# The hats of a deformable convolution: relus of ScalarE replaced by a clamp and direct high halves on VectorE and GpSimd

## What was changed

Groups 0 and 1 (VectorE): the high halves are written straight from the distances as min(d, 2048) - 2048, and a second operation writes the same clamp in float32 for the 64 rows of the low halves only, into a new tile. Groups 2 to 4 (GpSimd): the relu of ScalarE is gone; GpSimd makes the high halves with min and subtract straight from the distances, then the clamp of the 64 low rows, then the two low halves as before. GpSimd now waits for the distances, not for the relus.

```diff
+        CLAMPED = sb("CLAMPED", [P, 2, TAPS_IN_BANK * L])
...
             def high_halves(c):
                 t = taps_of(c)
-                pool.tensor_scalar(HS[:, t.start:t.stop, :], AB[:, c % 3, :].rearrange("p (t n) -> p t n", n=L), 1.0, 1.0,
-                                   ALU.mult, ALU.mult).then_inc(hi_ready, TAPS_IN_BANK)
+                pool.tensor_scalar(HS[:, t.start:t.stop, :], AB[:, c % 3, :].rearrange("p (t n) -> p t n", n=L), HATS, HATS,
+                                   ALU.min, ALU.subtract).then_inc(hi_ready, TAPS_IN_BANK)
+                pool.wait_ge(hi_ready, t.stop)
+                pool.tensor_scalar(CLAMPED[HALF:P, c % 2, :], AB[HALF:P, c % 3, :], HATS, HATS, ALU.min, ALU.subtract)\
+                    .then_inc(minus_hat, 1)
 
             def low_half(c, t):
                 n = (t - taps_of(c).start) * L
-                pool.wait_ge(hi_ready, taps_of(c).stop)
-                pool.tensor_tensor(HS[HALF:P, t, :], AB[HALF:P, c % 3, n:n + L], HS[HALF:P, t, :], ALU.subtract)\
+                pool.wait_ge(minus_hat, c + 1)
+                pool.tensor_tensor(HS[HALF:P, t, :], CLAMPED[HALF:P, c % 2, n:n + L], HS[HALF:P, t, :], ALU.subtract)\
                     .then_inc(lo_ready, 1)
...
                 pool.wait_ge(lo_ready, t.start)
-                pool.wait_ge(hat_ready, c - 1)
+                pool.wait_ge(abs_ready, c + 1)
                 high_halves(c)
...
-            def whole_hats(c):
-
-                act.wait_ge(abs_ready, c + 1)
-                act.activation(AB[:, c % 3, :], AB[:, c % 3, :], ACT.Relu, bias=col(HATCOL), scale=-1.0)\
-                    .then_inc(hat_ready, 1)
...
             distances(2)
-            whole_hats(2)
             keep_x(1)
...
             keep_x(3)
-            whole_hats(3)
             keep_x(4)
             distances(4)
-            whole_hats(4)
             keep_x(5)
...
                 dve.wait_ge(abs_ready, c + 1)
-                dve.tensor_scalar(AB[:, c, 0:n], AB[:, c, 0:n], HATS, HATS, ALU.min, ALU.subtract).then_inc(minus_hat, 1)
+                dve.tensor_scalar(HS[:, t.start:t.stop, :], part, HATS, HATS, ALU.min, ALU.subtract).then_inc(hi_ready, len(t))
+                dve.tensor_scalar(CLAMPED[HALF:P, c % 2, 0:n], AB[HALF:P, c, 0:n], HATS, HATS, ALU.min, ALU.subtract).then_inc(minus_hat, 1)
                 dve.wait_ge(minus_hat, c + 1)
-                dve.tensor_copy(HS[:, t.start:t.stop, :], part).then_inc(hi_ready, len(t))
                 dve.wait_ge(hi_ready, t.stop)
-                dve.tensor_tensor(HS[HALF:P, t.start:t.start + 1, :], part[HALF:P, 0:1], HS[HALF:P, t.start:t.start + 1, :],
+                dve.tensor_tensor(HS[HALF:P, t.start:t.start + 1, :], CLAMPED[HALF:P, c % 2:c % 2 + 1, 0:L], HS[HALF:P, t.start:t.start + 1, :],
                                   ALU.subtract).then_inc(lo_ready, 1)
```

More of the change, by code:

```diff
@@ L192, in build @@
             "ld_first ld_defw ld_cols ld_early ld_selph ld_selph_rest ld_selxy ld_dtw ld_wide ld_small ld_selbc ld_att ld_fold ld_stepb")
-        (bn_ve, bn_sd, bn_ready, off_done, py_ready, pyc_ready, pyh_ready, z_done, z_ready, z_last, zl_ready, selp_done, abs_ready, hat_ready, minus_hat,
+        (bn_ve, bn_sd, bn_ready, off_done, py_ready, pyc_ready, pyh_ready, z_done, z_ready, z_last, zl_ready, selp_done, abs_ready, minus_hat,
          hi_ready, lo_ready, xhat_done, wx_ready, yhat_done, m_ready, gather_done, yg_ready, wdt_done,
          wdt_ready, x1_ready, x1q_ready, rows_zero, ysc_ready, ld_convx, bc_first, bc_mid0) = sems(
-            "bn_ve bn_sd bn_ready off_done py_ready pyc_ready pyh_ready z_done z_ready z_last zl_ready selp_done abs_ready hat_ready minus_hat hi_ready lo_ready "
+            "bn_ve bn_sd bn_ready off_done py_ready pyc_ready pyh_ready z_done z_ready z_last zl_ready selp_done abs_ready minus_hat hi_ready lo_ready "
             "xhat_done wx_ready yhat_done m_ready gather_done yg_ready wdt_done wdt_ready x1_ready x1q_ready rows_zero ysc_ready ld_convx bc_first bc_mid0")
```

## The program it belongs to

```python
py = dy + ky + hh          # sampling rows, one per tap and pixel; px likewise
px = dx + kx + ww
sampled = _bilinear_gather(x, py, px)      # four corners, weights (1-wy)(1-wx), ...
y = jnp.einsum('ncphw,ocp->nohw', sampled, deform_w.reshape(COUT, CIN, P))
```

## Baseline

| | before |
|---|---|
| time, median of 3 | 77.05 us |
| the profiled execution's own time | 77.01 us |
| its span on the slowest core | 75.2 us |
| spans of the 8 cores | 74.6 to 75.2 us |
| PE / DVE / ACT / POOL busy | 66.9 / 56.5 / 49.3 / 24.8 us |

### Its profile

The page is one execution under the profiler, slowest core; times in us unless marked ns, Lnnn a source line. Parts: engine busy times, 40 slices in busy tenths (PEclk is TensorE's granted clock), DMA queues, the critical chain, the costliest instruction groups (busy, mean ns, idle before and its releaser), DMA issues.

```text
span 75.2 us, 1314 instructions; the slowest of 8 cores (74.6 to 75.2 us)
## 1 busy us (share of the span) xinstructions
PE 66.9 (89%) x436; PEld 43.6 (58%) x436; DVE 56.5 (75%) x108; ACT 49.3 (66%) x102; POOL 24.8 (33%) x49
## 2 busy tenths in 40 slices
PE   5999698889999999996999979979999998997940
PEld 2355476445463587764785738758875774755510
DVE  4407797897898195989999999999996288268720
ACT  1562899989832718999899994969940468229500
POOL 7930026488998403080000023134312005003200
PEclk9999999999999999999999999999999999999998
DMA  1879999950000000044440000000000000000001
GB/s 11 230 156 288 305 255 179 215 80 0 0 0 0 4 9 0 0 94 108 105 105 10 0 0 0 0 4 0 9 0 0 0 0 0 0 0 0 0 0 35
DMA packets 2902, 4.14 MB, mean 55 GB/s; under 512 B 880, under 2 KB 2448, under 8 KB 2768
## 3 DMA queue, kind: packets, MB, share of 16 engines
q1 hardware_dynamic: 2704, 4.00, 23.2%
q10 hardware_dynamic: 192, 0.06, 0.3%
HBM read 3.21 MB, written 0.07 MB: 44 GB/s over the span
## 4 chain that ended last, share of the span: by engine, by line
PE 58%; DVE 12%; issue 12%; ACT 10%; POOL 3%; POOLq 1%; DVEq 0%
PE PSUM L636 7%; PE PSUM L512 6%; PE PSUM L433 5%; DVE HST L1149 5%; PE PSUM L485 4%; PE PSUM L838 3%; PE PSUM L476 3%; PE PSUM L792 3%; PE PSUM L614 3%; PE PSUM L820 3%; PE PSUM L596 2%; DVE MN L1192 2%; PE PSUM L446 2%; PE PSUM L830 2%; DVE HC L1160 2%
## 5 line engine op out<-in xcount | busy, mean ns | idle before, releaser
L1149 DVE TENSOR_TENSOR_SCAN HST<-DA,DBX 128x512 f32<-128x512 f32 x10 | 12.4, 1236 | 0.5 <-ACT DA L949 0.3
L1083 DVE TENSOR_TENSOR MB<-PSUM,WX 128x1024 f32<-128x1024 f32 (+1 forms) x10 | 10.8, 1115 | 1.6 <-ACT WX L871 1.1
L636 PE MATMUL PSUM<-HC,WIDE 128*128 128x256 f32 x40 | 10.2, 382 | 0.0
L614 PE MATMUL PSUM<-BC,SELBC 128*128 128x256 bf16 x40 | 6.8, 273 | 1.4 <-DVE DBX L1135 0.5
L636 PEld LDWEIGHTS PSUM<-HC,WIDE 128*128 128x128 f32 x40 | 6.9, 190 | 1.0 <-DVE HC L1165 0.2
L333 POOL TENSOR_TENSOR HS<-AB,HS 64x256 f16<-64x256 f32 x7 | 4.6, 673 | 6.6 <-DVE HS L1073 6.3
L1135 DVE TENSOR_TENSOR DBX<-PSUM,U 128x512 f32<-128x512 f32 x10 | 6.7, 667 | 0.0
L433 PE MATMUL PSUM<-WARM 128*128 128x512 bf16 x14 | 5.7, 524 | 0.9 <-POOL WARM L309 0.9
L1160 DVE TENSOR_TENSOR HC<-HST,PSUM 128x512 f32<-128x512 f32 x9 | 6.1, 676 | 0.0
L871 ACT ACTIVATE WX<-PSUM 128x512 f32<-128x512 f32 x9 | 5.3, 592 | 1.1 <-PE PSUM L476 0.7
L614 PEld LDWEIGHTS PSUM<-BC,SELBC 128*128 128x128 f16 x40 | 3.3, 97 | 4.5 <-DVE HC L1160 1.2
(11 more groups left out here) (197 smaller groups left out, 147.9 us busy)
## 6 DMA issues: line engine op xcount, KB each, us to landing
WIDE<-in_wide SPq DMA_DIRECT2D x1, 1216.0 KB, 9.9
SMALLW<-in_small SPq DMA_DIRECT2D x1, 416.0 KB, 11.5
DTG<-DT SPq DMA_DIRECT2D x6, 64.0 KB, 2.0
U<-UP SPq DMA_DIRECT2D x6, 64.0 KB, 2.0
SELBC<-in_selbc SPq DMA_DIRECT2D x1, 256.0 KB, 11.5
FIRST<-in_first SPq DMA_DIRECT2D x1, 252.0 KB, 3.3
SELXY<-in_selxy SPq DMA_DIRECT2D x1, 192.0 KB, 3.6
SELPH<-in_selph SPq DMA_DIRECT2D x1, 192.0 KB, 3.9
```

Source lines behind the costliest of these rows:

```text
L614: mm = pe.matmul(bank(to)[:, j * L:(j + 1) * L], SELBC[:, SJ * t + SU * u + j, :], scan_order(BC[:, g, :], g), start=True, stop=True)
L636: mm = pe.matmul(to, WIDE[:, W_SUMC if g < NG else W_SUMH, :], scan_order(HC[:, n % 2, j, :], g), start=(n == 0 and j == 0), stop=last)
L1083: dve.tensor_tensor(MB[:, t % M_RING, chs[0]:chs[1], :], bank(HAT_BANKS[t % 2] + 1, 2).rearrange("p (c n) -> p c n", c=NC2)[:, chs[0]:chs[ ...
L1149: dve.tensor_tensor_scan(HST[:, i, :, :].rearrange("p s n -> p (s n)"), DA[:, n % DA_RING, :, :].rearrange("p s n -> p (s n)"), DBX[:, i, ...
```

## On the chip

Change in run time: +13.7%.

| | before | after |
|---|---|---|
| time, median | 77.07 us (77.03 to 77.17) | 87.69 us (87.51 to 87.71) |
| ratio, 95% interval | | 1.137 (1.135 to 1.139) |
| the profiled execution's own time | 77.01 us | 87.67 us |
| its span on the slowest core | 75.2 us | 85.9 us |
| GpSimd busy | 24.8 us | 34.5 us |

The kernel became 10.6 us slower, where 0.2 us faster was forecast. The busy shares of the page after, in 40 slices of 2.15 us, show where: POOL is full in slices 6 to 15, VectorE, ScalarE and TensorE all thin out in slices 7 to 13, and the granted clock drops in slices 8 to 10 and again in 13 to 16.

The account below looks back on a forecast made before the run. The prediction took TensorE's waits for GpSimd in the hats as the bound: 0.35 us gained, less 0.14 at tap 3 and 0.03 at tap 7, is 0.18; 77.05 - 0.18 = 76.87 us, range 76.65 to 77.25.

Parts of the forecast that it names:

- What bounds the hats: TensorE's chain through the hats, standing still for GpSimd 0.56 us before tap 3 and 0.35 us before tap 5.
- That GpSimd then runs without a break, and that tap 7 becomes the tight place: GpSimd groups 2 to 4, 2.81 us each; tap 7 ready at 19.19, TensorE there at 19.21, some 0.05 perhaps lost.
- I price it like the high halves, 0.62 us: GpSimd's added 64x512 clamp: 0.62 us, plus 0.09 us for the wait between two dependent steps.
- strongest way to the slow side: GpSimd's min and subtract or float32 result cost 0.15 us more an operation; kernel near 77.7 us; chance of slower 0.20.
- The forecast gain of 0.18 us: TensorE's hats: closed gap of 0.35 us at tap 5, less 0.14 at tap 3 and 0.03 at tap 7.
- 0.03 stood in the sum: TensorE at tap 7: the loss of 0.03 us subtracted in the forecast's sum.
- The relief of ScalarE: ScalarE without its relus brings the products of taps 1 and 2 forward, but they don't end the stage; no gain counted.

## Looking back

### Why the prediction was wrong

A tap is one of the nine sampling places of the 3x3 kernel; its hats are its interpolation weights, which GpSimd or VectorE splits into high and low halves for TensorE. The main cause of the 10.6 us is the price of one GpSimd operation. A scalar step with min and subtract on 512 columns takes GpSimd 1.92 us, where the copy of before, written as a product with 1 and again with 1, takes 0.62 us. Six such steps lie on GpSimd's path to tap 7, and TensorE waits for their results: 6 x 1.30 = 7.8 us. The waits let TensorE's clock fall, which cost another 2.86 us on the slowest core. With the two operations exchanged for products and nothing else altered the kernel took 77.03 us, the time of the kernel before.

**What bounds the hats: right.** The prediction said that TensorE stands still for GpSimd's low halves at taps 3 and 5, and that what is lost there goes to the end. After the change TensorE starts the hats of tap 7 at 27.21 us instead of 19.43, and those 7.78 us are all in the measured 10.62.

**That GpSimd then runs without a break, and that tap 7 becomes the tight place: right in kind.** The prediction had the low half of tap 7 ready at 19.19 us; with the measured step it is 19.19 + 6 x 1.30 = 26.99 us, within 0.12 us of the trace (27.11).

**"I price it like the high halves, 0.62 us": this is the step that failed.** The prediction took the time of a copy for the time of a clamp of the same size and left the first of the two changed operations, the high halves themselves, at its old price as well. On VectorE that holds: 0.43 us for either. On GpSimd it doesn't: measured by themselves behind all other work, min-subtract, min-product, product-subtract and product-min took 1.92 to 1.94 us, and only product-product and product-add 0.62 to 0.69. The kernel before had no GpSimd scalar step with min or subtract, so no row of it could carry this price; the sizes, types and waits that it did show said nothing of it. The prediction named the danger as its strongest way to the slow side, but with 0.15 us an operation, a guess without a row, where 1.30 was measured. The Trainium skill says in "GPSIMD Engine Reference", Engine selection, that one-input elementwise work on GpSimd is roughly at line rate. The product pair, 0.62 us against VectorE's 0.43, is not far from that; for min and subtract the measurement, 1.92 us against 0.43, says otherwise and decides.

**TensorE's clock: not in the prediction at all.** With waits of 3.45 and 2.73 us in front of taps 3 and 7, the granted clock of the slowest core was at the lower level, 1.2 GHz, by the end of each, and the work from tap 7 to the end of the gathers took 6.52 us at a mean of 0.52, against 3.66 us at 1.0 before. That is 2.86 of the 10.6 us. With idle matmuls put into the three waits the stretch took 3.64 us again and the kernel 85.31 us, 2.38 us less; 0.33 us of the difference to 2.86 was lost on the slowest core, where idle matmuls ran past their wait. The Trainium skill describes this in "TensorE: Matmul & The Clock Gate", on HAM oscillation: a matmul stream that stands still for data ahead of each short burst begins every burst at the low clock. The trace agrees in part, with 0.63 behind the wait of 3.45 us and 0.52 behind that of 2.73; but behind the wait of 0.97 us ahead of tap 5 it was 1.00, and on four of the eight cores, three of which had waited 2.73 or 2.74 us too, it was 1.00 behind tap 7 as well. Why these cores differ no run here shows. On the slowest core a wait of TensorE thus cost more than its length, and for the slow side the prediction should have had this term.

**The forecast gain of 0.18 us: not there either.** With products in place of the clamp, at the very 0.62 us that was assumed, the ratio to the kernel before was 1.0002 (0.9989 to 1.0015), and 76.87 us would be a ratio of 0.998. GpSimd began the first of its groups 0.15 us behind its last low half, where 0.02 was counted, and each group cost it 2.85 us rather than 2.81; together these two made the low half of tap 7 0.19 us later than forecast, and TensorE stood 0.14 us there, where 0.05 was expected (and 0.03 stood in the sum). The gain was a difference of small terms, and the errors in them were as large as the gain.

**The relief of ScalarE: rightly given no value.** Three relus of 0.7 us leave it; in the variant with products they were gone too, and it took 77.03 us.

### What to carry to other kernels

A copy's time prices another operation of the same shape only on an engine where that has been seen. On GpSimd ask for a row with the very pair of operations; where no such row is in the profile, time the pair first, or widen the range to hold three times the copy. And where a change can put waits of some microseconds in front of TensorE, add its clock to the slow side: on the slowest core the work behind the wait took 1.8 times as long.

### What the runs showed of the hardware

- GpSimd's scalar step with two operations on 128x512 float32 has two prices: 0.62 to 0.69 us for product-product and product-add, and 1.92 to 1.94 us for the four other pairs tried. With one operation and no second it takes 1.50 us, even a single product, so the product pair is the cheaper copy by 0.8 us. How a sum is written matters as well: a product and then subtracting 2048 took 1.94 us, a product and then adding -2048 took 0.62 us.
- Between 256 and 512 columns min and subtract grows from 1.07 to 1.94 us, from which I estimate 3.4 ns a column over a start of some 0.2 us. Rows and type make no difference: 64 rows to float32 took 1.92 us, 128 rows to float16 1.92 us, 128 rows to float32 1.94 us.
- Two tensors, product or subtract, take 1.26 us on 128x512, less than either a slow pair or a single scalar operation.
- VectorE shows nothing of this: 0.43 us on 128x512 for a copy and for min and subtract alike.
- After one and the same wait of 2.73 us TensorE's granted clock was 0.52 on one core and 1.00 on another, and the two cores' spans were 85.9 and 82.8 us.
